# A Mamba-style block on eight cores: the front loads, the signs and the first b rows are rearranged

## The chip, the cores and the metric

The kernel runs on all 8 cores of one Trainium2 chip. The time is the device time of the slowest core, in microseconds (us); the median of several runs is reported, and one execution is recorded by the profiler, on every core. The trace shown here is that of the slowest core unless another is named.

## The reference

Three steps for `x` (4, 512, 512) and a context `ctx` (4, 512, 256), all float32:

```python
z = layernorm(x)                                  # over the last axis, no weights
xi = einsum("ed,bld->bel", in_proj_w, ctx)        # 512 channels, 512 positions
u = silu(causal_conv(xi, conv_w, 4 taps) + conv_b)
x_dbl = einsum("ke,bel->bkl", x_proj_w, u)        # 16 rows dt_lo, 16 rows B, 16 rows C
delta = softplus(dt_proj_w @ dt_lo + dt_proj_b)
A = -exp(A_log)
state = state * exp(delta_t * A) + (delta_t * u_t) * B_t     # for every position t, 16 states a channel
y_t = sum_n(state * C_t)
x1 = x + swapaxes((y + D * u) * silu(z_as_channels))
q = ternary(weight)       # +1, 0, -1 by |w| > 0.7 * mean|row|, with the sign of w
out = x1 + layernorm(x1) @ q.T + bias
```

`z` is read with its 512 rows as the channels and its 512 columns as positions, so a row's mean and variance belong to a channel.

## The kernel before

**Work per core.** Four batches, two halves of the positions: core 2b + h does the 256 own positions of half h of batch b. The 512 channels are four tiles of 128 (`ET` = 4), with channels on partitions. A core of the second half needs the state at its beginning. It doesn't run the scan over the 256 positions before (`BEFORE`); for each channel and state n it sums `early_decay` x `early_drive` over them (`sum_early`), where `early_decay` is exp(-a * reach) and `early_drive` comes from TensorE: du turned, times a diagonal matrix of the B values (`diag_b`, made by `diagonal` from `b_turned` and an identity masked by the half). Then the own 256 positions go through a scan instruction, two states at a time.

**Head.** SyncE loads, in this order, two rows of in_proj weights and context (`w_and_ctx`), `small` (convolution taps, bias, x_proj weights, identity, A_log, mask, D), the other in_proj weights, `w_dt`, and, when those have landed, `w_ff` and the rows of x for the gate. TensorE projects tile by tile (`project_in`), ScalarE makes the last tap with the bias (`tap`), VectorE adds three taps (`add_tap`), ScalarE applies silu (`silu_u`). TensorE sums `x_proj` over the tiles, ScalarE copies the result to `x_dbl`, loads its table for exp and ln, and copies `b_turned`. SyncE writes the B and C rows to DRAM and reads them back spread over all partitions (`b_rows`, `c_rows`, four groups of four states each, in `ROWS_ORDER`). For the first tile delta is made in two pieces: Abs, Exp, Copy + 1 (`e_plus1`), Ln on ScalarE; `log_max`, `round_off`, `make_delta`, `make_du`, `make_reach` on VectorE.

**Ternary weights.** ScalarE takes |w| with a row sum (`absolute`) and the sign (`sign`), VectorE multiplies the sign by |w| > threshold, TensorE turns the blocks and subtracts the row mean (`turn_ternary(k, blocks)`), ScalarE copies the turned bank (`copy_ternary`). Block 0 has a bank of its own (`start`), blocks 1 to 3 share `y_sum`.

**The loop** runs over 64 steps (tile et, state n; 16 steps a tile) in each engine's own program; semaphores join them. A pair is two steps, a group four. Step k on ScalarE: `make_early_decay(k)`, `make_decay(k - 4)`, and what hand-written slots add (`ACT_SLOT`, `ACT_FIRST` for the first tile). On VectorE: `sum_early(k)`, every second step a scan four steps behind, every fourth `start_group`, and delta of the next tile in `DVE_SLOT`. On TensorE per pair: `make_early_drive`, slots for `project_dt` and `turn_du`, the turning in `PE_FIRST`, and the state sums eight pairs behind. On GpSimd per group: `make_drive` (du x b rows) and `weight` (state x c rows); `gate_rstd` ahead of group 3. Each engine runs its instructions in order, so a wait holds up everything behind it. The order in which the first tile's extra work stands is:

```python
ACT_FIRST = {"own_delta": 1, "seed": 2, "ternary": {3: 1, 7: 2, 11: 3}}
PE_FIRST = {"ternary": {1: (1, (2, 3)), 2: (2, (0, 1)), 3: (2, (2, 3)), 5: (3, (0, 1, 2, 3))}}
TAP_ORDER = ((0, 1), (0, 2), (0, 3), (1, 1), (1, 2), (1, 3), (2, 1), (2, 2), (3, 1), (2, 3), (3, 2), (3, 3))
```

Of the kernel before, what the change touches and what calls it, by code (L numbers as in the profile page):

```python
# [35 lines left out]
PN = 2  # L36
# [17 lines left out]
ROWS_ORDER = (("b", 0), ("b", 1), ("c", 0), ("b", 2), ("b", 3), ("c", 1), ("c", 2), ("c", 3))  # L54
# [36 lines left out]
def build(nc, w_and_ctx_h, small_h, w_dt_h, w_ffn, rows, xT, b_ff, out):  # L91
    with ExitStack() as ctx:
# [215 lines left out]
        def _(pool):  # L308
# [7 lines left out]
            def make_drive(group):  # L316
# [85 lines left out]
        def _(act):  # L402
            def tap(e):

                act.wait_ge(s_in_proj[e], 1)
                if e == 0:
                    act.wait_ge(ld_small, 16)
# [117 lines left out]
            for e in range(ET):  # L525
                sign(e)
# [477 lines left out]
```

## Time and profile before

| | |
|---|---|
| median of three runs | 124.01 us (123.91 to 124.73) |
| the profiled execution | 123.91 us, span 122.1 on core 3; the cores' spans go from 119.9 to 122.1 |
| TensorE (PE) busy | 100.6 us, 82% |
| VectorE (DVE) busy | 103.0 us, 84% |
| ScalarE (ACT) busy | 85.1 us, 70% |
| GpSimd (POOL) busy | 82.2 us, 67% |
| DMA | 9.03 MB, 74 GB/s over the span |

A span goes from a core's first to its last instruction; the execution's time lies 1.8 us above the longest span. Busy time is the time in which an engine had an instruction under way; it is a mean over stages with different limits, and for TensorE it contains pipelining. An idle stretch is put down to what ended it last.

### The profile page before, as it was taken

The page shows a single profiled execution, that of the slowest core. Times are in us where ns is not written, and L with a number is a line of the kernel's source. Part 1 is how long each engine was busy: PE and PEld are TensorE (multiplying, and loading weights), DVE is VectorE, ACT ScalarE, POOL GpSimd, SP SyncE. Part 2 cuts the span into 40 slices and gives each one's busy share as a digit, 9 for nine tenths or more (in the row PEclk, how much of TensorE's full clock was granted, in tenths as well). Part 3 has the DMA queues.
Part 4 walks back from the last instruction along what each step waited for, and adds up shares of the span by engine and source line. Part 5 has one row for each costly group of instructions (what it writes and reads, how often), then busy time and mean ns, then how long its engine had stood idle before and what let it go on. Part 6 is the DMA issues. An engine that isn't in the chain of part 4 may idle for free. (4 is left out here: it accounts for less than half of the span.)

```text
span 122.1 us, 1578 instructions; the slowest of 8 cores (119.9 to 122.1 us)
## 1 busy us (share of the span) xinstructions
PE 100.6 (82%) x436; PEld 71.5 (59%) x436; DVE 103.0 (84%) x266; ACT 85.1 (70%) x197; POOL 82.2 (67%) x55
## 2 busy tenths in 40 slices
PE   6759988895999745997826999966899999999880
PEld 6314532494787534855524585844678788777530
DVE  2027981999969999995799999999999999999881
ACT  4024649995899769999997999961999897021110
POOL 0044000099592899999999999998999985565300
PEclk9999999999999999999999999999999999999999
DMA  3933892019989993000000000000000000000004
GB/s 99 198 126 62 250 281 94 11 21 146 309 118 251 404 255 139 0 0 5 0 0 0 0 3 0 0 3 0 0 0 3 5 0 0 3 0 0 0 0 172
DMA packets 3947, 9.03 MB, mean 74 GB/s; under 512 B 305, under 2 KB 1233, under 8 KB 3938
## 3 DMA queue, kind: packets, MB, share of 16 engines
q1 hardware_dynamic: 3938, 8.93, 27.6%
q8 instruction: 3, 0.05, 0.2%
q14 instruction: 6, 0.05, 0.1%
HBM read 8.37 MB, written 0.56 MB: 73 GB/s over the span
## 5 line engine op out<-in xcount | busy, mean ns | idle before, releaser
L626 PE MATMUL early_drive<-diag_b,duT 128*128 128x256 f32 x128 | 33.5, 388 | 10.7 <-DVE early_decay L809 8.6
L325 POOL TENSOR_TENSOR drive<-du,b_rows 128x1024 f32<-128x1024 f32 x16 | 38.2, 2397 | 4.3 <-DMA b_rows<-bc_scratch 3.8
L626 PEld LDWEIGHTS early_drive<-diag_b,duT 128*128 128x128 f32 x128 | 23.1, 190 | 17.0 <-DVE early_decay L809 10.1
L470 ACT ACTIVATE decay<-own_delta,a_pos 128x256 f32<-128x256 f32 x64 | 29.6, 465 | 4.6 <-DVE weighted L830 4.0
L647 PE MATMUL y_sum<-weighted,small 128*128 128x256 f32 x128 | 32.0, 381 | 0.7 <-POOL weighted L339 0.7
L456 ACT ACTIVATE early_decay<-reach,a_pos 128x256 f32<-128x256 f32 x64 | 31.8, 499 | 0.0
L339 POOL TENSOR_TENSOR weighted<-weighted,c_rows 128x1024 f32<-128x1024 f32 (+1 forms) x13 | 28.4, 2188 | 4.1 <-DVE weighted L830 4.1
L830 DVE TENSOR_TENSOR_SCAN weighted<-decay,drive 128x512 f32<-128x512 f32 x24 | 29.2, 1217 | 0.0
L647 PEld LDWEIGHTS y_sum<-weighted,small 128*128 128x128 f32 x128 | 23.9, 190 | 6.9 <-issue 2.2
L809 DVE SCALAR_TENSOR_TENSOR early_decay<-early_decay,early_drive 128x256 f32<-128x256 f32 x64 | 25.7, 412 | 2.3 <-ACT early_decay L456 2.1
L753 DVE SCALAR_TENSOR_TENSOR conv<-decay,small,conv 128x511 f32<-128x511 f32 (+2 forms) x9 | 6.6, 747 | 7.4 <-ACT conv L408 7.2
L830 DVE TENSOR_TENSOR_SCAN decay<-decay,drive 128x512 f32<-128x512 f32 x8 | 9.8, 1225 | 0.1
L379 POOL TENSOR_SCALAR neg_mean_w<-row_sum 128x4 f32<-128x4 f32 x1 | 0.2, 223 | 13.4 <-DVE abs_w L891 13.4
L809 DVE DVE_READ_ACCUMULATOR early_decay<-early_decay,early_drive 128x1 f32 x64 | 8.9, 139 | 0.0
L408 ACT ACTIVATE conv<-decay,small 128x512 f32<-128x512 f32 x3 | 2.3, 778 | 8.3 <-PE decay L590 8.3
L590 PE MATMUL decay<-w_and_ctx 128*128 128x512 f32 x12 | 6.0, 622 | 2.2 <-DMA w_and_ctx<-in_w_and_ctx 2.2
L441 ACT ACTIVATE own_delta<-proj 128x255 f32<-128x255 f32 x4 | 1.5, 383 | 7.0 <-DVE reach L798 6.3
L311 POOL TENSOR_TENSOR diag_b<-masked_ident,b_turned 128x1024 f32<-128x1024 f32 x3 | 5.6, 1896 | 0.4 <-ACT b_turned L532 0.4
L843 DVE TENSOR_TENSOR weighted<-decay,c_rows 128x512 f32<-128x512 f32 x8 | 5.6, 699 | 0.1
L375 POOL TENSOR_SCALAR masked_ident<-small 128x128 f32<-128x128 f32 x1 | 0.6, 611 | 7.3 <-DMA small<-in_small 7.3
L590 PEld LDWEIGHTS decay<-w_and_ctx 128*128 128x128 f32 x12 | 2.1, 193 | 5.6 <-DMA w_and_ctx<-in_w_and_ctx 4.2
L690 PE MATMUL proj<-u,small 128*48 128x512 f32 x8 | 4.2, 611 | 0.9 <-ACT u L413 0.8
(110 smaller groups left out, 145.7 us busy)
## 6 DMA issues: line engine op xcount, KB each, us to landing
b_rows<-bc_scratch SPq DMA_DIRECT2D x4, 512.0 KB, 10.7
c_rows<-bc_scratch SPq DMA_DIRECT2D x4, 512.0 KB, 14.8
w_ff<-in_w_ffn SPq DMA_DIRECT2D x1, 1024.0 KB, 8.3
gate<-in_rows SPq DMA_DIRECT2D x1, 1024.0 KB, 10.6
w_and_ctx<-in_w_and_ctx SPq DMA_DIRECT2D x2, 320.0 KB, 4.5
x1T<-in_xT SPq DMA_DIRECT2D x1, 512.0 KB, 18.0
out<-x1b SPq DMA_DIRECT2D x2, 256.0 KB, 2.1
w_and_ctx<-in_w_and_ctx SPq DMA_DIRECT2D x1, 384.0 KB, 6.5
```

The costliest lines, as they stand in the source:

```text
L311: pool.tensor_tensor(diag_b[:, g], masked_ident[:].unsqueeze(1).unsqueeze(1).broadcast_to([P, CH, GN, P]), b_turned[:, :, g * GN:(g + 1) * ...
L325: pool.tensor_tensor(drive[:, group % DRIVE_RING], du[:, et % 2, BEFORE:].unsqueeze(1).broadcast_to([P, GN, OWN]), b_rows[:, g * GN:(g + 1 ...
L339: pool.tensor_tensor(slot, slot, c_rows[:, g * GN + first:g * GN + last, :], ALU.mult).then_inc(s_pool_weighted, 1)
L456: act.activation(early_decay[:, k % EARLY_RING, :], reach[:, et % 2, :], ACT.Exp, scale=a_pos[:, et, n:n + 1]).then_inc(s_early_decay, 1)
L470: last = act.activation(decay[:, pair % DECAY_RING, half:half + OWN], own_delta[:, et % 2, :], ACT.Exp, scale=a_pos[:, et, n:n + 1])
L590: last = pe.matmul(in_banks[e], w_in[e][:, k, :], cT[:, k, :], start=(k == 0), stop=(k == KM - 1))
L626: last = pe.matmul(early_drive[:, pair % 2, c * PN * P:(c + 1) * PN * P], duT[:, et % 2, c, :], diag_b[:, g, c, j:j + PN, :].rearrange("p ...
L647: last = pe.matmul(y_sum[:, 0:OWN], ident, weighted[:, group % WEIGHTED_RING, pair % PG * PN + i, :], start=False, stop=(p == NP - 1 and i ...
L753: dve.scalar_tensor_tensor(conv[:, e, k:], in_banks[e][:, 0:L - k], taps[:, e, DC - 1 - k:DC - k], conv[:, e, k:], ALU.mult, ALU.add).then ...
L809: dve.scalar_tensor_tensor(faded, faded, 1.0, driven, ALU.mult, ALU.mult, accum_out=start[:, k:k + 1]).then_inc(s_start, 1)
L830: dve.tensor_tensor_scan(state, decay[:, pair % DECAY_RING, :], drive[:, group % DRIVE_RING, j:j + PN, :].rearrange("p n t -> p (n t)"), 0 ...
L843: dve.tensor_tensor(weighted[:, group % WEIGHTED_RING, j:j + PN, :], decay[:, pair % DECAY_RING, :].rearrange("p (n t) -> p n t", n=PN), c ...
```

## The change

- The front loads become one array, loaded in three column ranges: (in_proj weights of tile 0, taps, bias, context of the positions before), (own context, weights of tile 1), (weights of tiles 2 and 3, and the rest of `small`). Both halves of the context carry three columns of the positions ahead of them. `w_ff` is issued when the first range has landed, the gate rows when `w_ff` has.
- Tile 0 is projected, tapped and convolved in two halves of 256 positions.
- The signs move from ScalarE to GpSimd as half signs (w >= 0, less 0.5); the copy of the ternary block doubles them. ScalarE's order of `absolute`, `silu_u` and `tap` changes: `absolute(0)` ahead of `silu_u(1)` and `tap(3)`, `absolute(3)` ahead of `silu_u(3)`.
- The table for exp and ln is loaded ahead of the copy to `x_dbl`. `ln_e` goes ahead of `e_plus1`, `a_pos` between the pieces.
- The b rows of group 0 are spread over the partitions by TensorE (`spread_b0`, a column of the identity as weights) and copied by ScalarE (`copy_b0`) after `copy_own_delta(0)`. Their DMA goes.
- The turning of ternary block 0 begins ahead of the loop and ends in it; all four blocks share `y_sum`, so each waits for the copy of the one before. The copies stand at steps 2, 5, 8, 13.
- The fourth `diagonal` moves from VectorE to GpSimd, behind `make_drive(0)`. Half of the gate's statistics moves into step 3 of the loop, the seed to step 10.
- The numbers of matmuls that only keep TensorE running change.

```diff
...
-ROWS_ORDER = (("b", 0), ("b", 1), ("c", 0), ("b", 2), ("b", 3), ("c", 1), ("c", 2), ("c", 3))
+ROWS_ORDER = (("b", 1), ("c", 0), ("b", 2), ("b", 3), ("c", 1), ("c", 2), ("c", 3))
...
+FRONT_PARTS = {"w_in0": KM * P, "taps": ET * DC, "conv_bias": ET, "ctx0": KM * (DC - 1 + BEFORE),
+               "ctx1": KM * (DC - 1 + OWN), "w_in1": KM * P,
+               "w_in2": KM * P, "w_in3": KM * P, "w_x": ET * (DR + 2 * DS), "ident": P, "a_log": ET * DS, "mask": 1,
                "d_skip": ET}
+FRONT_LOADS = ("w_in0", "ctx1", "w_in2")
...
-WARM_UP, KEEP_WARM, WARM_TO_X_DBL = 6, 4, 7
+WARM_UP, KEEP_WARM, WARM_TO_X_DBL = 8, {"ctx1": 3, "u2": 1, "u3": 4}, 3
...
-ACT_FIRST = {"own_delta": 1, "seed": 2, "ternary": {3: 1, 7: 2, 11: 3}}
+ACT_FIRST = {"own_delta": 1, "copy_b0": 1, "seed": 10, "ternary": {2: 0, 5: 1, 8: 2, 13: 3}}
...
+DVE_FIRST = {"stats": 3}
+PE_FIRST = {"ternary": {0: (0, (2, 3)), 1: (1, (0, 1)), 2: (1, (2, 3)), 3: (2, (0, 1)), 4: (2, (2, 3)),
+                        6: (3, (0, 1, 2, 3))}}
+HALVED = 1
+TAP_ORDER = (*((e, half, k) for e in range(HALVED) for half in range(2) for k in range(1, DC)),
+             (1, 0, 1), (1, 0, 2), (1, 0, 3), (2, 0, 1), (2, 0, 2), (3, 0, 1), (2, 0, 3), (3, 0, 2), (3, 0, 3))
...
-        in_banks = [decay[:, 0, :], decay[:, 1, :], decay[:, 2, :], early_drive[:, 0, :]]
+        half_banks = [[decay[:, 0, :], early_drive[:, 1, :]]]
+        in_banks = [None, decay[:, 1, :], decay[:, 2, :], early_drive[:, 0, :]]
...
-        ternary_banks = [start[:]] + [y_sum[:]] * (ET - 1)
+        ternary_banks = [y_sum[:]] * ET
+        b0_banks = [decay[:, i, :] for i in range(PG)]
...
+            for i, loaded in enumerate(ld_front):
+                cols = slice(bounds[i], bounds[i + 1])
+                sp.dma_start(front[:, cols], front_h[:, cols]).then_inc(loaded, 16)
             sp.dma_start(w_dt[2 * DS:, :], w_dt_h).then_inc(ld_w_dt, 16)
-            sp.wait_ge(ld_w_rest, 16)
+            sp.wait_ge(ld_first, 16)
             sp.dma_start(w_ff[:], w_ffn.rearrange("(e p) i -> p e i", p=P)).then_inc(ld_ff, 16)
+            sp.wait_ge(ld_ff, 16)
             sp.dma_start(gate[:], rows.rearrange("(e p) l -> p e l", p=P)).then_inc(ld_rows, 16)
...
+                if group == 0:
+                    pool.wait_ge(s_b0_copied, PG)
+                elif et == 0:
                     pool.wait_ge(ld_b[g], 16)
...
+            pool.wait_ge(ld_ff, 16)
+            for e in range(ET):
+                pool.tensor_scalar(half_sign[:, e, :], w_ff[:, e, :], 0.0, 0.5, ALU.is_ge, ALU.subtract).then_inc(s_half_sign, 1)
             pool.wait_ge(s_ternary, ET)
...
+                if group == 0:
+                    diagonal(NG - 1)
...
+                if k == 0:
+                    act.wait_ge(s_b0_copied, PG)
...
+            def copy_b0():
+                for i in range(PG):
+                    act.wait_ge(s_b0_spread, i + 1)
+                    act.activation(b_rows[:, PN * i:PN * (i + 1), :].rearrange("p n t -> p (n t)"), b0_banks[i],
+                                   ACT.Copy).then_inc(s_b0_copied, 1)
...
-            tap(0)
+            tap(0, 0)
+            tap(0, 1)
             tap(1)
             silu_u(0)
             tap(2)
+            absolute(0)
             silu_u(1)
             tap(3)
-            absolute(0)
             absolute(1)
             silu_u(2)
             absolute(2)
+            absolute(3)
             silu_u(3)
-            absolute(3)
-            for e in range(ET):
-                sign(e)
+            act.preload_act_table_set("natural_log_exp_and_others")
             act.wait_ge(s_x_proj, 1)
...
+            def spread_b0():
+
+                for n in range(GN):
+                    last = pe.matmul(b0_banks[n // PN][:, n % PN * OWN:(n % PN + 1) * OWN],
+                                     ident[0:DS, n:n + 1].broadcast_to([DS, P]), x_dbl[0:DS, BEFORE:],
+                                     start=True, stop=True)
+                    if n % PN == PN - 1:
+                        last.then_inc(s_b0_spread, 1)
...
-                if k > 1 and blocks[0] == 0:
+                if k > 0 and blocks[0] == 0:
                     pe.wait_ge(s_ternary_copied, k)
...
+            pe.wait_ge(ld_first, 16)
+            project_in(0, 0)
+            keep_warm(y_sum, KEEP_WARM["ctx1"])
+            pe.wait_ge(ld_second, 16)
+            project_in(0, 1)
+            project_in(1)
+            pe.wait_ge(ld_third, 16)
+            for e in range(2, ET):
+                project_in(e)
...
-            pe.wait_ge(s_b_copied, 1)
-            turn_ternary(0, range(ET))
-            turn_ternary(1, (0, 1))
+            spread_b0()
+            turn_ternary(0, (0, 1))
             turn_du(0)
...
-            gate_moments(range(ET))
+            gate_stats_of(range(0, ET // 2))
...
-                if et == 0 and n == DVE_FIRST["diagonal"]:
-                    dve.wait_ge(s_b_copied, 1)
-                    dve.wait_ge(s_mask, 1)
-                    diagonal(NG - 1)
+                if et == 0 and n == DVE_FIRST["stats"]:
+                    gate_stats_of(range(ET // 2, ET))
+                    gate_moments(range(ET))
...
```

## Rows read from the trace of the kernel before

**Rows 1.** Spans of the cores, and their mean granted clock.

```profile
core 3: 122.1 us, clock 1.000
...
core 7: 119.9 us, clock 0.972
```

**Rows 2.** Timeline of core 7, loop's beginning (start, us, engine, line, operation).

```profile
29.01 2.89 DVE L758 TENSOR_TENSOR diag_b<-masked_ident,b_turned 128x1024 f32<-128x1024 f32 x1
```

**Rows 3.** Timeline of core 3, 0 to 20 us (in brackets: idle before, releaser).

```profile
6.56 1.12 PE L590 MATMUL decay<-w_and_ctx 128*128 128x512 f32 x2 [0.96 <-DMA w_and_ctx<-in_w_and_ctx]
7.71 0.61 POOL L375 TENSOR_SCALAR masked_ident<-small 128x128 f32<-128x128 f32 x1 [7.28 <-DMA small<-in_small]
...
8.30 2.35 POOL L377 TENSOR_SCALAR diag_d<-small 128x128 f32<-128x128 f32 x4
...
8.62 3.70 PE L590 MATMUL decay<-w_and_ctx 128*128 128x512 f32 x8 [0.94 <-DMA w_and_ctx<-in_w_and_ctx]
...
10.65 0.78 ACT L408 ACTIVATE conv<-decay,small 128x512 f32<-128x512 f32 x1 [2.15 <-PE decay L590]
...
11.46 3.76 DVE L753 SCALAR_TENSOR_TENSOR conv<-decay,small,conv 128x511 f32<-128x511 f32 x5 [0.60 <-ACT conv L408]
...
16.91 0.63 ACT L485 ACTIVATE abs_w<-w_ff 128x512 f32<-128x512 f32 x1 [1.81 <-DMA w_ff<-in_w_ffn]
...
19.29 0.61 ACT L413 ACTIVATE u<-conv 128x512 f32<-128x512 f32 x1
```

**Rows 4.** DMA issues (KB each, us from issue to landing): core 3, then core 7.

```profile
w_ff<-in_w_ffn SPq DMA_DIRECT2D x1, 1024.0 KB, 8.3
...
w_ff<-in_w_ffn SPq DMA_DIRECT2D x1, 1024.0 KB, 5.4
```

**Rows 5.** Timeline of core 3, 20 to 32 us.

```profile
20.42 2.17 ACT L489 ACTIVATE sign_w<-w_ff 128x512 f32<-128x512 f32 x4
...
21.14 0.75 DVE L891 SCALAR_TENSOR_TENSOR abs_w<-abs_w,threshold,sign_w 128x512 f32<-128x512 f32 x1 [0.42 <-ACT sign_w L489]
...
22.50 0.57 ACT L529 ACTIVATE x_dbl<-proj 48x512 f32<-48x512 f32 x1
23.09 1.28 ACT L530 ACT_TABLE_LOAD   x1
...
23.84 2.47 DVE L862 BATCH_NORM_STATS2 gate_stats<-gate 128x6 f32<-128x512 f32 x4
...
24.62 0.59 ACT L420 ACTIVATE e_abs<-proj 128x512 f32<-128x512 f32 x1
...
24.66 5.60 POOL L311 TENSOR_TENSOR diag_b<-masked_ident,b_turned 128x1024 f32<-128x1024 f32 x3 [0.43 <-ACT b_turned L532]
...
25.69 0.42 ACT L430 ACTIVATE e_plus<-e_abs 128x257 f32<-128x257 f32 x1
...
26.50 0.41 DVE L766 SCALAR_TENSOR_TENSOR proj<-proj,ln_e 128x257 f32<-128x257 f32 x1
...
31.38 1.25 DVE L758 TENSOR_TENSOR diag_b<-masked_ident,b_turned 128x1024 f32<-128x1024 f32 x1
```

**Rows 6.** Timeline of core 3, 29 to 45 us, the loop's first tile.

```profile
29.18 0.90 ACT L456 ACTIVATE early_decay<-reach,a_pos 128x256 f32<-128x256 f32 x2
...
31.10 0.50 ACT L456 ACTIVATE early_decay<-reach,a_pos 128x256 f32<-128x256 f32 x1
...
31.91 5.26 POOL L325 TENSOR_TENSOR drive<-du,b_rows 128x1024 f32<-128x1024 f32 x2 [1.64 <-DMA b_rows<-bc_scratch]
...
32.33 0.58 ACT L493 ACTIVATE ternary<-y_sum 128x512 f32<-128x512 f32 x1
...
33.02 1.12 PE L599 MATMUL proj<-x_dbl,w_dt 17*128 17x512 f32 x2
...
35.06 1.03 PE L626 MATMUL early_drive<-diag_b,duT 128*128 128x256 f32 x4
...
36.35 0.49 ACT L456 ACTIVATE early_decay<-reach,a_pos 128x256 f32<-128x256 f32 x1
```

More of the change, by code:

```diff
@@ L102, in build @@
         bc_dram = nc.dram_tensor("bc_scratch", [2 * DS, OWN], F32).ap()
-        w_and_ctx = sb("w_and_ctx", [P, KM, DI + L])
-        small = sb("small", [P, SMALL])
+        front = sb("front", [P, FRONT])
         w_dt = sb("w_dt", [2 * DS + DR + 1, DI])
-        cT = w_and_ctx[:, :, P:P + L]
-        w_in = [w_and_ctx[:, :, 0:P]] + [w_and_ctx[:, :, L + e * P:L + (e + 1) * P] for e in range(1, ET)]
         def part(name):
-            first = sum(list(SMALL_PARTS.values())[:list(SMALL_PARTS).index(name)])
-            return small[:, first:first + SMALL_PARTS[name]]
+            return front[:, front_at(name):front_at(name) + FRONT_PARTS[name]]
+        cT = front[:, front_at("ctx0"):front_at("ctx0") + KM * (2 * (DC - 1) + L)].rearrange("p (h k t) -> p k h t", h=2, k=KM)
+        w_in = [part(f"w_in{e}").rearrange("p (k c) -> p k c", k=KM) for e in range(ET)]
         ident = part("ident")
@@ L561, in _ @@
                         copy_own_delta(0)
+                    if n == ACT_FIRST["copy_b0"]:
+                        copy_b0()
                     if n == ACT_FIRST["seed"]:
@@ L682, in _ @@
             keep_warm(proj, WARM_UP)
-            for e in range(ET):
-                project_in(e)
-            pe.wait_ge(ld_small, 16)
-            for e in range(ET):
-                if e < 2:
-                    keep_warm(y_sum, KEEP_WARM)
+            pe.wait_ge(ld_first, 16)
[7 more added lines that the diff above has]
+                project_in(e)
+            for e in range(ET):
+                keep_warm(y_sum, KEEP_WARM.get(f"u{e}", 0))
                 pe.wait_ge(s_u, e + 1)
@@ L882, in _ @@
             dve.memset(own_delta[:, :, 0:1], -FAR).then_inc(s_fill, 1)
-            for e, k in TAP_ORDER:
-                add_tap(e, k)
+            for e, half, k in TAP_ORDER:
+                add_tap(e, half, k)
             dve.wait_ge(s_abs_w, ET)
@@ L961, in _ @@
                                          ALU.add).then_inc(s_out, 1)
-_INS = ["w_and_ctx", "small", "w_dt", "w_ffn", "rows", "xT", "b_ff"]
+_INS = ["front", "w_dt", "w_ffn", "rows", "xT", "b_ff"]
 def kernel(x, ctx_1024, L0_xattn_in_proj_w, L0_xattn_conv_w, L0_xattn_conv_b, L0_xattn_x_proj_w,
@@ L985 @@
              "ident": np.eye(P, dtype=np.float32), "a_log": by_tile(L0_xattn_A_log), "d_skip": by_tile(L0_xattn_D)}
+    for e in range(ET):
+        parts[f"w_in{e}"] = by_contraction(w_inT[:, e * P:(e + 1) * P])
     w_dt = np.concatenate([np.asarray(L0_xattn_dt_proj_w).T, np.asarray(L0_xattn_dt_proj_b)[None]], axis=0)
@@ L991 @@
         before = ctx_1024[b, 0:BEFORE] if half else np.zeros((BEFORE, DM), np.float32)
-        w_and_ctx = np.concatenate([w_inT[:, 0:P], before.T, ctx_1024[b, own].T, w_inT[:, P:]], axis=1)
+        padded = np.concatenate([np.zeros((DC - 1, DM), np.float32), before, ctx_1024[b, own]])
+        parts["ctx0"], parts["ctx1"] = by_contraction(padded[:DC - 1 + BEFORE].T), by_contraction(padded[BEFORE:].T)
         parts["mask"] = np.full((P, 1), half, np.float32)
-        small = np.concatenate([parts[name] for name in SMALL_PARTS], axis=1)
+        front = np.concatenate([parts[name] for name in FRONT_PARTS], axis=1)
         rows = np.concatenate([x[b][:, others], x[b][:, own]], axis=1)
-        arrays = [w_and_ctx, small, w_dt, L0_ffn_weight, rows, x[b, own].T, L0_ffn_bias]
+        arrays = [front, w_dt, L0_ffn_weight, rows, x[b, own].T, L0_ffn_bias]
         maps.append({f"in_{n}": laid(a) for n, a in zip(_INS, arrays)})
```

100 lines of the change are left out of this document (45 added, 55 removed).

## Prediction

> **What bounds the kernel now.** I read the spans of the cores first, then the chain that ended last, then the timelines of the first 45 us. The chain shows a closed loop: VectorE sets the pace from the loop's start, and at the end TensorE runs its sums without a gap. The question for this change, which lies wholly ahead of the loop and in the loop's first channel tile, is what a shift there is worth at the end. The cores answer it. On core 3 VectorE's own `diagonal` begins at 31.38 and the span ends 90.7 us later; on core 7 it begins at 29.01 and the span ends 90.9 us later [rows 1, 2, 5]. So a start earlier by 2.4 brings an end earlier by 2.2: head time counts nearly one for one. The same pair says who paces the first steps. On core 7 that `diagonal` took 2.89 instead of 1.25, and only 0.2 of the 1.64 lost came through. VectorE thus has 1.4 us of slack there; what stands close behind it is ScalarE's queue of `early_decay` and `decay`. Work taken off VectorE there (the `diagonal`) is worth little, work put on ScalarE there is paid.
>
> All sums are made on core 3, the slowest, against the profiled execution: 123.91, that is 1.8 beyond its span of 122.1, and 0.1 under the median of 124.01. One per cent, 1.24 us, is about what a measurement of this kernel can tell from no change.
>
> **Front loads and tile 0 halved.** Before, the second context load (640 KB in all) lets TensorE on at 6.56, `small` (845 KB) lands by 7.71, the rest (1229 KB) by 8.62 [rows 3]. Now the first two ranges hold 802 KB, so the second range lands between 6.6 and 7.7; I take 7.2, nearer to the 845 KB row. The first range (406 KB) and the first half of tile 0 are through before that and cost nothing; their cover is the wait for the second range. Then: half of tile 0 0.93 and tile 1 1.85 (two tiles take 3.70), one `tap` 0.78, handovers 0.1: VectorE begins tile 1 at 10.85, against 11.46 [rows 3]. Nine taps of 0.75 (five take 3.76) end at 17.6. The third range (1263 KB, about 8.7) feeds tile 2 only after tile 1 has left TensorE, so it hides.
>
> One wait is new here: `absolute(0)` needs `w_ff` and now stands ahead of `silu_u(1)` and `tap(3)` on ScalarE; behind them wait VectorE's taps of tile 3. `w_ff` is issued when the first range has landed, near 5, instead of 8.6. From issue to landing it took 8.3 on core 3 and 5.4 on core 7, with the gate rows behind it [rows 4]; so it lands between 10.4 and 13.3, I take 12. VectorE wants `tap(3)` by 10.85 + 3.75 = 14.6, and after the landing come 0.63 + 0.55 + 0.78; the wait costs nothing up to a landing at 12.6, and 0.7 at 13.3.
>
> **Signs, table load, order of the logarithm.** `silu_u(3)` comes behind `silu_u(2)` and two `absolute` of about 0.6 each, so it runs from 17.85 to 18.5 instead of 19.29 [rows 3]. Before, `x_dbl` then waited for the four signs, 2.17, and began at 22.50 [rows 5]. Now ScalarE has the table load in front of it, 1.28 [rows 5], while TensorE's last product over 512 columns needs no more than the 1.12 of a `project_dt` [rows 6]: `x_dbl` begins at 19.8, 2.7 earlier. Before, the table load and two small steps stood between the end of `x_dbl` (23.07) and `e_abs` (24.62), 1.55; now only `project_dt` does, about 1.2, and 0.35 goes. The logarithm in front of the `e_plus` copy saves one copy of 0.42 ahead of `log_max` [rows 5]. Sum: `log_max(0)` at 23.0 instead of 26.50, **3.5 earlier**.
>
> VectorE must be free by then: four products of `abs_w` (0.68 each, 0.75 with the tail) from 18.1 to 20.8, and half of the statistics (2.47 for four) to 22.05 [rows 5]; slack 0.95. GpSimd pays for the signs. Its nearest row is `diag_d`, 0.59 for 128 columns [rows 3]; 512 columns cost between 0.59 and four times that, 2.35. I take 1.5, so the four run from 12 to 18. At 2.35 they end at 21.4, the last product waits and `log_max` comes 0.6 later; so 0 to 0.6, I take 0. The first `diagonal` of GpSimd follows `b_copied` as before and is then still ahead of its reader. The gate rows, now issued when `w_ff` has landed (12), are wanted by 20.8; `w_ff`, of the same size, took 8.3 at worst beside another load, so alone they are there.
>
> With the bounds (second range 6.6 to 7.7, `w_ff` 10.4 to 13.3, signs) the head gains 2.4 to 4.1.
>
> Here a rule speaks against the change. On core 7 the VectorE product with two inputs in SBUF took 2.89, not 1.25, while GpSimd ran `drive` [rows 2, 5]. The Trainium skill, "SBUF — State Buffer", section "Who interferes with whom", says that a VectorE instruction with two SBUF inputs contends with a GpSimd instruction that reads SBUF, and whichever came first blocks the other for its whole length; the trace agrees, with 1.64 lost to a `drive`. By that rule the signs may hold up the products; this is rival C.
>
> **The loop's first tile.** All times here are on the old trace's clock, as if the head had not moved. ScalarE leaves `copy_own_delta(0)` at 31.10 [rows 6]. Now come two `copy_b0` of 0.48 (a copy of that size, the one at 32.33, lets the next instruction start 0.48 later), `early_decay(2)` 0.40 (half of a pair at 0.90, less the tail), and then ternary 0, from 32.46 to 33.04. TensorE may overwrite the one bank left, `y_sum`, only then. Its order from there is: half of ternary 1, about 1.0; pair 2, about 0.9 (1.03 with its tail); `project_dt(1)` and the other half, 2.04 (a `project_dt` began at 33.02 and pair 3, after it and half a turning, at 35.06) [rows 6]. That ends at 37.0, with the result usable at 37.15. ScalarE stands at ternary 1 already at 32.46 + 0.48 + 5 x 0.40 = 34.94. It **waits 2.2 us for TensorE**, and behind it stand `early_decay(6)` and (7), on which VectorE's steps wait. Before, ternary 1 was turned ahead of the loop's second step and ScalarE had it at 32.33; from there to `early_decay(7)` were 4.02, of which 0.48 + 4 x 0.40 fall ahead of `early_decay(6)` or are the copy itself, leaving 1.94. Now it is 37.15 + 0.48 + 1.94 = 39.57 against 36.35 [rows 6]: 3.2 later. By parts: copies of b0 0.96, ternary 0 0.48, the seed moved away -0.43, the wait 2.2. VectorE waited for that very step before, within 0.1, and runs without a gap from then to `reach(1)`; one idle stretch of 0.2 closes. **The loop loses 3.0.** From `reach(1)` on each engine has its old order, all shifted alike, so nothing gives it back. Bounds: with a faster turning and half a `project_dt` hidden 2.4; with copies at their full 0.58 and matmuls at their full tails 3.4.
>
> The rest hides in that wait. The statistics moved into the loop (1.24 and four small) fall where VectorE waits. b0's spread frees `drive(0)` from its DMA (1.64 idle ahead of 31.91) but ties it to `copy_b0` at about 32.1, no earlier; the last `diagonal` on GpSimd (1.9, 5.60 for three) stands ahead of `drive(1)`, which VectorE wants only at its delayed step 8 [rows 5, 6]. The b0 transfer gone brings the other rows earlier. Spread and half a turning on TensorE ahead of the loop end before `du` is there.
>
> **Sum.** 123.91 - 3.5 + 3.0 = 123.4. With the bounds, 123.91 - 4.1 + 2.4 = 122.2 to 123.91 - 2.4 + 3.4 = 124.9.
>
> **Rivals.** A, *the round trip is absorbed*: only ScalarE's own added work counts (0.96 + 0.48 - 0.43 = 1.0), since VectorE later idles some 2 us behind the sigmoids, where a lead could be won back. For it: core 7's loss vanished. Against: that loss was VectorE's, and ScalarE is the late one at the sigmoids too. 123.91 - 3.5 + 1.0 = 121.4. B, *slower*: `w_ff` queues behind the third range, lands late, and `absolute(0)` blocks `tap(3)`. Each us after 12.6 is a us lost; at 14.5, 9.5 from issue (8.3 was seen), the head gains 1.6 and the time is 125.3. It decides from 14.3 on, where the loop's loss exceeds the head's gain by 1.24. For it: core 3's 8.3; against: the gate rows no longer compete. C, *the port*: signs at 2.35 and a collision as on core 7 in the products, 1.64 less the slack 0.95 on top of late signs: the head gains about 2.2, the time is 124.7. D, *head better*: the second range lands as early as its lower end and `w_ff` by 11: gain 4.3, 122.6.
>
> **How the numbers follow.** Forecast 0.45, A 0.25, B 0.14, C 0.06, D 0.10. A and the better ends of D and of the forecast give faster by over 1% 0.32; B and the worst ends 0.18 slower; the rest, 0.50, within 1%. The range takes in A and nearly B: 121.3 to 125.0.
>
> **What would show it.** Right: `log_max(0)` near 23 on the slowest core, `x_dbl` behind the table load near 19.8, no sign on ScalarE; then ScalarE idle about 2 us ahead of ternary 1, released by TensorE, and from `log_max(0)` to `own_delta(1)` some 3 us more than the old 17.2. Wrong: ternary 1 without a wait, or VectorE busy through it (A); an idle ScalarE ahead of `absolute(0)` with `tap(3)` late (B); products of `abs_w` far above 0.75 (C). The forecast fails most easily in the two large terms of opposite sign, each known to about 0.7.

## The result, and the profile after

The changed kernel takes 126.29 us (median of four runs, 126.13 to 126.51) against 124.37 for the kernel before on the same chip: ratio 1.018 [1.014, 1.023], slower by 1.8%. The forecast was 123.4, with a range up to 125.0; the measured time lies above it. The profiled execution of the changed kernel is 126.13, its longest span 124.3. Some executions of these kernels fall into a slower state, in which the cores of one die show a lower granted clock; they are left out of the times and ratios below, and of a profile taken in it only the cores of the other die are read.

First the page of the changed kernel (core 3): span, busy time, and the granted clock in 40 slices of 3.1 us.

```profile
span 124.3 us, 1598 instructions; the slowest of 8 cores (123.1 to 124.3 us)
PE 105.3 (85%) x444; PEld 76.9 (62%) x444; DVE 103.1 (83%) x268; ACT 84.9 (68%) x196; POOL 91.0 (73%) x60
PEclk9999999965799999999996799999999999999999
```

The signs now lie on GpSimd (91.0 busy instead of 82.2). TensorE is busy 4.7 us longer, and in slices 9 to 11, from about 25 to 34 us, its granted clock is down to 0.5 to 0.7, where it was 0.9 or more throughout on core 3 before. The loop starts in that stretch. The cores answer as [rows 1] did before, but now they are nearly alike:

```profile
core 3: 124.3 us, clock 0.959
...
core 7: 123.4 us, clock 0.971
```

The head is next: the timeline of core 3 from 4 to 27 us, answering to [rows 3, 5] (start, us, engine, line, operation; in brackets the idle time before and its releaser).

```profile
4.81 0.39 SPq L299 DMA_DIRECT2D w_ff<-in_w_ffn  x1
...
7.36 1.14 PE L615 MATMUL early_drive<-front 128*128 128x259 f32 x4 [0.61 <-DMA front<-in_front]
...
11.07 3.76 DVE L791 SCALAR_TENSOR_TENSOR conv<-decay,front,conv 128x511 f32<-128x511 f32 x5 [0.41 <-ACT conv L427]
...
13.09 0.63 ACT L506 ACTIVATE abs_w<-w_ff 128x512 f32<-128x512 f32 x1 [0.33 <-DMA w_ff<-in_w_ffn]
13.14 7.61 POOL L392 TENSOR_SCALAR half_sign<-w_ff 128x512 f32<-128x512 f32 x4 [0.94 <-DMA w_ff<-in_w_ffn]
...
15.03 0.75 DVE L791 SCALAR_TENSOR_TENSOR conv<-early_drive,front,conv 128x511 f32<-128x511 f32 x1 [0.20 <-ACT conv L427]
...
18.14 1.16 PE L607 MATMUL y_sum<-ones 128*128 128x128 f32 x8
18.23 0.61 ACT L432 ACTIVATE u<-conv 128x512 f32<-128x512 f32 x1
...
18.86 1.28 ACT L550 ACT_TABLE_LOAD   x1
18.92 1.06 DVE L926 SCALAR_TENSOR_TENSOR abs_w<-abs_w,threshold,half_sign 128x512 f32<-128x512 f32 x1
...
19.23 1.06 PE L725 MATMUL proj<-u,front 128*48 128x512 f32 x2
...
20.32 0.59 ACT L553 ACTIVATE x_dbl<-proj 48x512 f32<-48x512 f32 x1 [0.18 <-PE proj L725]
...
22.25 0.60 ACT L439 ACTIVATE e_abs<-proj 128x512 f32<-128x512 f32 x1 [0.64 <-PE proj L623]
...
23.78 0.43 DVE L798 SCALAR_TENSOR_TENSOR proj<-proj,ln_e 128x257 f32<-128x257 f32 x1 [0.57 <-ACT ln_e L449]
...
25.73 0.69 PE L642 MATMUL decay<-front,du 128*128 128x128 f32 x2 [1.44 <-DVE du L823]
```

The reader sees the chain of the head link by link: `silu_u(3)` at 18.23 (19.29 before), `x_dbl` at 20.32 (22.50), `log_max(0)` at 23.78 (26.50). The head is 2.72 earlier there. The issues and landings, answering to [rows 4], show `w_ff` there at 13.1 (4.81 + 8.3) and the gate rows, issued then, some 7 us later, ahead of the statistics at 21.9:

```profile
w_ff<-in_w_ffn SPq DMA_DIRECT2D x1, 1024.0 KB, 8.3
gate<-in_rows SPq DMA_DIRECT2D x1, 1024.0 KB, 7.1
```

Then the loop's first tile on core 3, answering to [rows 6].

```profile
26.73 0.89 ACT L475 ACTIVATE early_decay<-reach,a_pos 128x256 f32<-128x256 f32 x2
...
26.89 2.07 PE L656 MATMUL early_drive<-diag_b,duT 128*128 128x256 f32 x4 [0.47 <-ACT duT L466]
...
28.41 1.08 ACT L512 ACTIVATE b_rows<-decay 128x512 f32<-128x512 f32 x2
...
29.07 0.42 DVE L841 SCALAR_TENSOR_TENSOR early_decay<-early_decay,early_drive 128x256 f32<-128x256 f32 x1 [1.03 <-PE early_drive L656]
...
29.18 0.63 PE L692 MATMUL y_sum<-front,neg_mean_w 128*128 128x128 f32 x2
...
30.71 0.60 ACT L517 ACTIVATE ternary<-y_sum 128x512 f32<-128x512 f32 x1 [0.82 <-PE y_sum L692]
...
32.48 0.42 DVE L841 SCALAR_TENSOR_TENSOR early_decay<-early_decay,early_drive 128x256 f32<-128x256 f32 x1 [2.54 <-PE early_drive L656]
...
35.95 0.39 PE L692 MATMUL y_sum<-front,neg_mean_w 128*128 128x128 f32 x2
...
36.37 0.60 ACT L517 ACTIVATE ternary<-y_sum 128x512 f32<-128x512 f32 x1 [3.11 <-PE y_sum L692]
```

ScalarE waits for TensorE's turning as forecast, but twice, 0.82 and 3.11. VectorE, too, waits for TensorE in the first steps, 1.03 and 2.54. Pair 0 took 2.07 for the work that took 1.03 in [rows 6], and a turning matmul pair 0.63 at 29.18 where it took 0.39 at 35.95. The windows give the reason: stretches of core 3, after and then before (stretch, length, busy time of each engine, granted clock, DMA).

```profile
24.00:25.00 1.00, 0.29 (x3) 0.09 (x1) 0.86 (x3) 0.97 (x5) 1.00 (x2) 1.00 0.64 172
25.00:26.00 1.00, 0.27 (x2) 0.28 (x2) 0.96 (x3) 0.25 (x1) 1.00 (x2) 0.78 0.82 160
26.00:28.00 2.00, 1.53 (x5) 0.95 (x5) 1.83 (x5) 1.18 (x3) 1.89 (x2) 0.50 0.89 270
...
30.00:32.00 2.00, 2.00 (x8) 1.73 (x7) 0.00 (x0) 1.29 (x4) 2.00 (x2) 0.50 0.95 129
32.00:33.00 1.00, 1.00 (x8) 0.91 (x8) 0.52 (x3) 1.00 (x4) 1.00 (x1) 0.81 1.11 152
```

```profile
24.00:25.00 1.00, 0.62 (x4) 0.37 (x4) 1.00 (x2) 0.99 (x4) 0.56 (x2) 1.00 0.07 20
25.00:26.00 1.00, 1.00 (x12) 1.00 (x11) 1.00 (x3) 0.94 (x3) 1.00 (x1) 1.00 0.00 0
26.00:28.00 2.00, 1.58 (x15) 1.39 (x13) 1.83 (x9) 1.93 (x6) 2.00 (x2) 1.00 0.56 70
```

Before, TensorE turned the first ternary blocks while VectorE made delta. With that work gone from there it is busy 0.29 and 0.27 us in the two us from 24 to 26, and then its clock is at 0.5, the 1.2 GHz level, from 26 to 32: the stretch in which ScalarE now waits for it. On the other cores the clock falls there too, on six of them for half as long.

Two marks carry the account from here: E, the first `early_decay`, and D, `copy_own_delta(1)`. Before, core 3 had E at 29.18 and D at 43.74; after, 26.73 and 45.96. D before and after:

```profile
43.74 0.38 ACT L441 ACTIVATE own_delta<-proj 128x255 f32<-128x255 f32 x1 [1.82 <-DVE reach L798]
```

```profile
45.96 0.38 ACT L460 ACTIVATE own_delta<-proj 128x255 f32<-128x255 f32 x1 [1.16 <-DVE reach L830]
```

So the head gains 2.45 at E, the loop's first tile loses 4.67 (19.23 instead of 14.56 from E to D), and from D to the end are 78.4, as before. On the profiled execution: 123.91 - 2.45 + 4.67 = 126.13, the measured time. On the other cores E to D goes from 14.6 to between 18.2 and 18.7. Their heads gain less than core 3's, 0.1 to 2.3 at E (median of the eight cores 27.88 before, 26.65 after): core 3 had the latest head before, and the slowest core sets the time.

### The profile page after: what moved, and what is told of

The parts are those of the page before. It is cut to its first block and busy times, and to the rows that moved or that the text cites. A ratio compares the mean times of both kernels' runs of the same rounds, so it can differ in the third digit from the quotient of the medians.

```text
span 124.3 us, 1598 instructions; the slowest of 8 cores (123.1 to 124.3 us)
## 1 busy us (share of the span) xinstructions
PE 105.3 (85%) x444; PEld 76.9 (62%) x444; DVE 103.1 (83%) x268; ACT 84.9 (68%) x196; POOL 91.0 (73%) x60
## 5 line engine op out<-in xcount | busy, mean ns | idle before, releaser
L656 PE MATMUL early_drive<-diag_b,duT 128*128 128x256 f32 x128 | 36.3, 410 | 10.0 <-DVE early_decay L841 8.0
L656 PEld LDWEIGHTS early_drive<-diag_b,duT 128*128 128x128 f32 x128 | 24.6, 203 | 17.1 <-DVE early_decay L841 7.7
L677 PE MATMUL y_sum<-weighted,front 128*128 128x256 f32 x128 | 32.8, 389 | 0.5 <-POOL weighted L351 0.5
L677 PEld LDWEIGHTS y_sum<-weighted,front 128*128 128x128 f32 x128 | 24.3, 193 | 6.9 <-POOL weighted L351 2.4
L791 DVE SCALAR_TENSOR_TENSOR conv<-decay,front,conv 128x511 f32<-128x511 f32 (+5 forms) x9 | 5.8, 657 | 5.4 <-ACT conv L427 5.2
L392 POOL TENSOR_SCALAR half_sign<-w_ff 128x512 f32<-128x512 f32 x4 | 7.6, 1927 | 0.9 <-DMA w_ff<-in_w_ffn 0.9
L321 POOL TENSOR_TENSOR diag_b<-masked_ident,b_turned 128x1024 f32<-128x1024 f32 x4 | 7.5, 1894 | 0.0
L689 PE MATMUL y_sum<-front,abs_w 128*128 128x128 f32 x32 | 7.1, 306 | 0.0
L689 PEld LDWEIGHTS y_sum<-front,abs_w 128*128 128x128 f32 x32 | 5.9, 216 | 1.8 <-issue 1.1
L692 PE MATMUL y_sum<-front,neg_mean_w 128*128 128x128 f32 x32 | 6.7, 293 | 0.0
L427 ACT ACTIVATE conv<-decay,front 128x512 f32<-128x512 f32 (+1 forms) x3 | 2.1, 707 | 5.7 <-PE decay L615 5.7
```

The source lines that it names most:

```text
L321: pool.tensor_tensor(diag_b[:, g], masked_ident[:].unsqueeze(1).unsqueeze(1).broadcast_to([P, CH, GN, P]), b_turned[:, :, g * GN:(g + 1) * ...
L392: pool.tensor_scalar(half_sign[:, e, :], w_ff[:, e, :], 0.0, 0.5, ALU.is_ge, ALU.subtract).then_inc(s_half_sign, 1)
L656: last = pe.matmul(early_drive[:, pair % 2, c * PN * P:(c + 1) * PN * P], duT[:, et % 2, c, :], diag_b[:, g, c, j:j + PN, :].rearrange("p ...
L677: last = pe.matmul(y_sum[:, 0:OWN], ident, weighted[:, group % WEIGHTED_RING, pair % PG * PN + i, :], start=False, stop=(p == NP - 1 and i ...
L689: pe.matmul(turned, abs_w[:, e, k * P:(k + 1) * P], ident, start=True, stop=False)
L692: last = pe.matmul(turned, neg_mean_w[:, e:e + 1].broadcast_to([P, P]), ident, start=False, stop=True)
```

## The experiments

E to D and D to the end are read from each core's timeline. Ratios are to the kernel before, timed on the same chip in the same batch.

**1. TensorE kept running ahead of the loop.**

```diff
...
             turn_ternary(0, (0, 1))
+            keep_warm(early_drive[:, 1, :], 7)
             turn_du(0)
+            keep_warm(early_drive[:, 1, :], 2)
...
```

> The changed kernel with matmuls that only keep TensorE running between its half turning and du (7), and behind turn_du (2). Round trip (the forecast's step): ScalarE's wait of 3.1 us for the turning of block 1 shrinks to about 2.2 and no more, since it is set by the order; the time falls by 1.0 to 1.7, to about 125. Clock (rival: TensorE's half clock at the loop's start is the whole of what the loop loses beyond ScalarE's added copies): the granted clock stays at 1.0, the wait all but goes and the time falls by 3, to about 123. Copies (rival: ScalarE's added work alone): no change, 126.3.

125.75 us, ratio 1.016 [1.013, 1.020]. Timeline of core 3, the copies of ternary 0 and 1 and the mark D:

```profile
29.40 0.61 ACT L517 ACTIVATE ternary<-y_sum 128x512 f32<-128x512 f32 x1
...
34.26 0.60 ACT L517 ACTIVATE ternary<-y_sum 128x512 f32<-128x512 f32 x1 [2.30 <-PE y_sum L692]
...
43.85 0.38 ACT L460 ACTIVATE own_delta<-proj 128x255 f32<-128x255 f32 x1 [1.15 <-DVE reach L832]
```

At full clock the first wait is gone and the second is 2.30; E to D is 17.73 on seven cores (and 16.89 on core 7, whose clock still fell). So at full clock the new order of the first tile, the two copies of b rows in it included, costs 17.73 - 14.56 = 3.2 us, and the clock the rest: 0.5 on most cores, 1.5 on core 3. Little of it reaches the end. The clock now falls inside the loop, and D to the end grows to 80.1 on core 3, the slowest. Its windows show the stretch:

```profile
25.00:26.00 1.00, 1.00 (x11) 0.93 (x9) 1.00 (x3) 0.16 (x1) 1.00 (x2) 1.00 0.74 152
40.00:42.00 2.00, 0.29 (x1) 0.32 (x2) 1.97 (x5) 1.97 (x7) 0.00 (x0) 0.77 0.86 134
42.00:44.00 2.00, 2.00 (x7) 1.65 (x7) 2.00 (x4) 0.85 (x3) 1.56 (x7) 0.50 0.55 118
...
46.00:48.00 2.00, 2.00 (x9) 1.82 (x9) 1.52 (x5) 0.79 (x2) 2.00 (x1) 0.52 0.02 6
```

The first line is the us in which the changed kernel had 0.27 of matmul work. Here it is full, and the clock falls at 41.1 instead, in a stretch from 38.9 to 41.7 in which TensorE has nothing to do until VectorE's sums are done.

**2. The copies of blocks 1 and 2 at later steps.**

```diff
-ACT_FIRST = {"own_delta": 1, "copy_b0": 1, "seed": 10, "ternary": {2: 0, 5: 1, 8: 2, 13: 3}}
+ACT_FIRST = {"own_delta": 1, "copy_b0": 1, "seed": 10, "ternary": {2: 0, 7: 1, 11: 2, 13: 3}}
...
-PE_FIRST = {"ternary": {0: (0, (2, 3)), 1: (1, (0, 1)), 2: (1, (2, 3)), 3: (2, (0, 1)), 4: (2, (2, 3)),
+PE_FIRST = {"ternary": {0: (0, (2, 3)), 1: (1, (0, 1)), 2: (1, (2, 3)), 4: (2, (0, 1)), 5: (2, (2, 3)),
...
```

> The changed kernel with the copies of ternary blocks 1 and 2 moved on ScalarE from steps 5 and 8 to 7 and 11, and the turning of block 2 one pair later. Round trip: the wait of 3.1 us ahead of the copy at step 5 goes, early_decay(6) and (7) come some 3 us earlier, and the time falls by 2 to 3, to about 123.8. Clock: the half clock is still there ahead of step 2, so at most 1 us, 125.3. Copies: no change, 126.3.

126.68 and 126.94 us, 1.026 [1.022, 1.030]: no faster than the changed kernel. On cores 0 to 3, E to D shrinks to between 16.3 and 17.0, and the copy of block 1 no longer waits. But D to the end grows, to 79.5 on core 3 and to 81.1 or 81.2 on the three others. Part of that is the last copy, at step 13, which waits for its turning, by 0.6 on core 3 and 1.6 to 2.1 on the others; on core 1:

```profile
48.00 0.60 ACT L517 ACTIVATE ternary<-y_sum 128x512 f32<-128x512 f32 x1 [2.11 <-PE y_sum L692]
```

On cores 0 to 2 the clock falls to 0.5 between 43.4 and 44.9 and stays there until 46.8 to 48.3, while the last block is turned; on core 3 it stays at 1.0 there. Later slots put the wait off; they don't take it away.

**3. The turning put back ahead of the loop.** Block 0 in its own bank, whole, and half of block 1 are turned ahead of `turn_du(0)`, as in the kernel before. All else stays as changed.

```diff
-ACT_FIRST = {"own_delta": 1, "copy_b0": 1, "seed": 10, "ternary": {2: 0, 5: 1, 8: 2, 13: 3}}
+ACT_FIRST = {"own_delta": 1, "copy_b0": 1, "seed": 10, "ternary": {3: 1, 7: 2, 11: 3}}
...
-PE_FIRST = {"ternary": {0: (0, (2, 3)), 1: (1, (0, 1)), 2: (1, (2, 3)), 3: (2, (0, 1)), 4: (2, (2, 3)),
-                        6: (3, (0, 1, 2, 3))}}
+PE_FIRST = {"ternary": {1: (1, (2, 3)), 2: (2, (0, 1)), 3: (2, (2, 3)), 5: (3, (0, 1, 2, 3))}}
...
-        ternary_banks = [y_sum[:]] * ET
+        ternary_banks = [start[:]] + [y_sum[:]] * (ET - 1)
...
-            turn_ternary(0, (0, 1))
+            pe.wait_ge(s_b_copied, 1)
+            turn_ternary(0, range(ET))
+            turn_ternary(1, (0, 1))
             turn_du(0)
...
+            copy_ternary(0)
             copy_duT(0)
...
```

> The changed kernel with the ternary turning as in the kernel before: block 0 and half of block 1 ahead of the loop, block 0 in a bank of its own, its copy ahead of the loop. Round trip: from the first early_decay to copy_own_delta(1) 15.1 us instead of 19.2, the time falls by 4, to about 122.2. Clock: TensorE is busy until du, the clock stays up, also about 122 to 123. Copies: the copy of block 0 alone leaves the loop, 0.5 less, 125.8.

122.34 us, 0.988 [0.985, 0.992]: the same head, and the kernel goes from 1.8% slower to 1.2% faster. The same three instructions as in experiment 1, on core 3:

```profile
24.96 0.60 ACT L516 ACTIVATE ternary<-start 128x512 f32<-128x512 f32 x1
...
29.91 0.60 ACT L516 ACTIVATE ternary<-y_sum 128x512 f32<-128x512 f32 x1
...
41.33 0.38 ACT L459 ACTIVATE own_delta<-proj 128x255 f32<-128x255 f32 x1 [1.40 <-DVE reach L832]
```

Neither copy waits, and E to D is 15.0 on six cores. On cores 5 and 6 the clock fell ahead of the loop all the same; there the copy of block 0 waited (1.29 on core 5) and E came 1 to 2 us later, with E to D at 14.5.

**4 and 5. The b rows of group 0 by DMA, in the changed kernel and in that of experiment 3.**

```diff
-ROWS_ORDER = (("b", 1), ("c", 0), ("b", 2), ("b", 3), ("c", 1), ("c", 2), ("c", 3))
+ROWS_ORDER = (("b", 0), ("b", 1), ("c", 0), ("b", 2), ("b", 3), ("c", 1), ("c", 2), ("c", 3))
...
-                if group == 0:
-                    pool.wait_ge(s_b0_copied, PG)
-                elif et == 0:
+                if et == 0:
...
-                    if n == ACT_FIRST["copy_b0"]:
-                        copy_b0()
...
-            spread_b0()
...
```

> The changed kernel with group 0 of the b rows by DMA again, without spread_b0 and copy_b0. Round trip: ScalarE reaches ternary 0 and with it the whole round trip 1.0 earlier, 125.3. Clock: TensorE has still less to do ahead of du, the half clock comes as early or earlier, 126.3 or more. Copies: the two copies gone are all that the loop loses, 125.3 or less, down to 124.

> The changed kernel with the turning ahead of the loop (as in e3_ahead) and with group 0 of the b rows by DMA. Round trip: with its wait gone, ScalarE's two copies count on their own, first early_decay to copy_own_delta(1) falls from 14.98 to 14.5, the time from 122.3 to about 121.8. Copies hidden (rival): the DMA lands too late for drive(0) on the earlier head, VectorE's first scan waits, no gain, 122.3 or up to 123.

Experiment 4: 125.74 us, 1.017 [1.014, 1.020], the changed kernel's time within its interval; E to D is 18.2 on five cores and up to 19.1. Experiment 5: 121.52 us, 0.975 [0.971, 0.980]; E to D is 14.5 to 14.6 on every core, against 15.0 in experiment 3. The two `copy_b0` cost 0.5 us where nothing covers them. The ratio moves by more, 1.3 points; no core's clock falls ahead of the loop in the profile of experiment 5, as two did in that of experiment 3, but whether that is the rest stays open. In the changed kernel the copies cost nothing: without them ScalarE waits 0.7 to 1.8 for the turning of block 0, against 0 to 0.8 with them.

**6. The turning alone.** The kernel before with the changed kernel's places for turning and copies, and nothing else: experiment 3's edit, the other way round.

```diff
-ACT_FIRST = {"own_delta": 1, "seed": 2, "ternary": {3: 1, 7: 2, 11: 3}}
+ACT_FIRST = {"own_delta": 1, "seed": 2, "ternary": {2: 0, 5: 1, 8: 2, 13: 3}}
...
-        ternary_banks = [start[:]] + [y_sum[:]] * (ET - 1)
+        ternary_banks = [y_sum[:]] * ET
...
-            pe.wait_ge(s_b_copied, 1)
-            turn_ternary(0, range(ET))
-            turn_ternary(1, (0, 1))
+            turn_ternary(0, (0, 1))
             turn_du(0)
...
```

> The kernel before with the ternary turning alone moved into the loop as the change has it (blocks in one bank, copies at steps 2, 5, 8, 13); nothing else changed. Round trip: turned block 1 is there 4.0 us after the copy of block 0, ScalarE waits some 1.7 us, from the first early_decay to copy_own_delta(1) 16.8 instead of 14.6, and up to 1.5 more where TensorE's clock falls: 2.2 to 3.5 slower than before, a ratio of 1.018 to 1.028. Head (rival: the turning hurts only on the earlier head, since b0's copies and the earlier du stand against it): no more than 1.005.

128.46 us, 1.030 [1.023, 1.036]. E to D is 17.9 to 19.2 on the old head. The two copies on core 7, the slowest:

```profile
33.23 0.60 ACT L494 ACTIVATE ternary<-y_sum 128x512 f32<-128x512 f32 x1 [1.38 <-PE y_sum L662]
...
38.81 0.60 ACT L494 ACTIVATE ternary<-y_sum 128x512 f32<-128x512 f32 x1 [3.02 <-PE y_sum L662]
```

The same two waits with nothing else changed, and the clock falls there on every core, as in the changed kernel. Taking the turning out of the changed kernel and putting it into the old one give the same size with opposite sign: this one part is the cause of the slowdown.

**7. The signs back on ScalarE, in the kernel of experiment 3.**

```diff
             silu_u(3)
+            for e in range(ET):
+                act.activation(half_sign[:, e, :], w_ff[:, e, :], ACT.Sign).then_inc(s_half_sign, 1)
             act.preload_act_table_set("natural_log_exp_and_others")
...
-            for e in range(ET):
-                pool.tensor_scalar(half_sign[:, e, :], w_ff[:, e, :], 0.0, 0.5, ALU.is_ge, ALU.subtract).then_inc(s_half_sign, 1)
...
```

> e3_ahead with the signs on ScalarE again, behind silu_u(3) and ahead of the table load. The forecast's head term: x_dbl waits for four signs of 2.17 together and the table load behind them, 2.1 later than in e3_ahead, VectorE is then the later one by little; the time rises from 122.3 to 124.2. Rival: the products on VectorE bound log_max on their own (GpSimd's signs end late), so the signs cost less than 1.

126.31 us, 1.014 [1.009, 1.019], 2.6 points worse than experiment 3. `x_dbl` starts at 21.83 instead of 19.92 (medians of the cores): the signs on GpSimd are worth 1.9 us there. The rest comes with the clock, which falls ahead of the loop on every core, between 23.1 and 25.4. Timeline of core 3:

```profile
22.51 0.23 PE L729 MATMUL start<-front,x_dbl 16*128 16x16 f32 x1 [1.73 <-ACT x_dbl L551]
...
26.89 0.63 PE L691 MATMUL start<-front,neg_mean_w 128*128 128x128 f32 x2
...
29.27 0.60 ACT L513 ACTIVATE ternary<-start 128x512 f32<-128x512 f32 x1 [2.58 <-PE start L691]
```

TensorE waits 1.73 for `x_dbl`, then turns at 0.63 a pair instead of 0.39, `turn_du(0)` queues behind the turning, and E comes at 31.28 instead of 26.35.

**8. Two matmuls instead of four that keep TensorE running ahead of the last `x_proj` product**, in the kernel of experiment 3.

```diff
-WARM_UP, KEEP_WARM, WARM_TO_X_DBL = 8, {"ctx1": 3, "u2": 1, "u3": 4}, 3
+WARM_UP, KEEP_WARM, WARM_TO_X_DBL = 8, {"ctx1": 3, "u2": 1, "u3": 2}, 3
```

> e3_ahead with 2 instead of 4 matmuls that keep TensorE running ahead of the last x_proj product, which stood in that product's way by 0.4 us in the changed kernel's trace. Way: log_max(0) 0.4 earlier, the time 121.9. Clock (rival): TensorE's clock falls ahead of the product, which then costs as much or more, 122.3 to 123.

122.09 us, 0.980 [0.975, 0.986]; the intervals of 3 and 8 overlap. The chain of the head gets 0.28 shorter: from `silu_u(3)` to `log_max(0)` 5.27 instead of 5.55.

**9. The fourth `diagonal` back on VectorE, in the kernel of experiment 3.**

```diff
-DVE_FIRST = {"stats": 3}
+DVE_FIRST = {"stats": 3, "diagonal": 1}
...
-                if group == 0:
-                    diagonal(NG - 1)
...
+                if et == 0 and n == DVE_FIRST["diagonal"]:
+                    dve.wait_ge(s_b_copied, 1)
+                    dve.wait_ge(s_mask, 1)
+                    diagonal(NG - 1)
...
```

> e3_ahead with the fourth diagonal back on VectorE, at step 1 of the loop. The forecast: VectorE has slack there, the diagonal is worth little, 122.3, first early_decay to copy_own_delta(1) 15.0 to 15.1. Rival: on the earlier head it meets GpSimd's drive as on core 7 of the kernel before, 1.25 to 2.9 on a pacing VectorE, 15.5 or more, 123 to 124.

122.27 us, 0.984 [0.976, 0.993]; E to D 14.98, as in experiment 3. Moving it is worth nothing that these runs show.

**10 and 11. Parts of the head, undone in the kernel of experiment 5**: the table load behind the copy to `x_dbl`, and `e_plus1` ahead of `ln_e`.

```diff
-            act.preload_act_table_set("natural_log_exp_and_others")
             act.wait_ge(s_x_proj, 1)
...
+            act.preload_act_table_set("natural_log_exp_and_others")
...
```

```diff
-                act.activation(ln_e[:, cols], e_abs[:, cols], ACT.Ln, bias=1.0).then_inc(s_log, 1)
                 act.activation(e_plus1[:, cols], e_abs[:, cols], ACT.Copy, bias=1.0).then_inc(s_plus_one, 1)
+                act.activation(ln_e[:, cols], e_abs[:, cols], ACT.Ln, bias=1.0).then_inc(s_log, 1)
```

> e5_ahead_b0dma with the table load behind the copy to x_dbl, as in the kernel before. The forecast's term: x_dbl itself comes about 0.2 earlier, e_abs 0.35 later from there, so log_max(0) 0.15 to 0.35 later, 121.8. Rival: the two small steps that stood beside it (b_turned, a_pos) were the delay, and the load behind x_dbl hides under TensorE: 121.5 or less.

> e5_ahead_b0dma with the logarithm behind e_plus1 again. The forecast's term: log_max(0) 0.4 later, the start of the loop 0.4 later, 121.9. Rival: round_off then waits for nothing, the two orders meet again at du and the loop starts at the same time: 121.5.

Table load behind: 121.61 us, 0.978 [0.970, 0.985]; from `silu_u(3)` to `x_dbl` 2.10 as in experiment 5, from `x_dbl` to `log_max(0)` 3.52 against 3.46. `e_plus1` ahead: 121.83 us, 0.979 [0.973, 0.985]; from `x_dbl` to `log_max(0)` 3.76 against 3.46. So in the timelines the table load's place is worth 0.06 us and the order of the logarithm 0.30; the intervals of the times overlap that of experiment 5.

**12. The best of it**: turning ahead of the loop, b rows of group 0 by DMA, and the shorter filler of experiment 8.

> e5_ahead_b0dma with 2 instead of 4 matmuls ahead of the last x_proj product, the two edits that helped together. If they add up: log_max(0) near 23.1, the time 121.0 to 121.5, a ratio of about 0.972 to the kernel before. If they don't (the clock falls ahead of the loop instead): 121.5 or more.

121.27 us (121.00 to 121.39), 0.975 [0.969, 0.981]: faster than both kernels. From experiment 5, whose interval overlaps it, it can't be told apart.

## Why the prediction was wrong, point by point

**The step that failed is the size of the loop's term**: "The loop loses 3.0". The mechanism was right in its place, its engines and its order: ScalarE waits at ternary 1, released by TensorE, and experiments 3 and 6 show that this part alone decides the sign. At full clock the step also had the right size: forecast 3.0 with a wait of 2.2, measured 3.2 with a wait of 2.30 (experiment 1). But it took all durations of TensorE from rows at full clock, and on core 3 the term is 4.67. The missing 1.5 is the clock at its lower level from 26 to 32 us, as experiment 1 shows. The upper bound of 3.4 did not hold, since the bounds came from rows at one clock only. The trace of before had a warning that went unread: the edit takes from TensorE the work that kept it busy from 24.6 to 27.6, and no step of the prediction asked what its clock does then. That the clock can fall was to be seen in the same trace, on cores 1, 2, 5 and 7: at 0.5 for some 7 us, between 42 and 52.

**The head's term was too large as well**: 3.5 forecast at `log_max(0)`, 2.72 measured there and 2.45 at E. The miss of 0.78 falls in three places. `silu_u(3)` began at 18.23, not 17.85: 0.22 from the taps of tile 1 (11.07 instead of 10.85), the rest from the wait for `tap(3)`. From there to `x_dbl` it took 2.09 instead of 1.95: TensorE's filler matmuls from 18.14 stood in front of the last product, which began at 19.23 though `silu_u(3)` had ended at 18.84. From `x_dbl` to `log_max(0)` it took 3.46 instead of 3.2: the table's 0.35 was 0.06, the logarithm's 0.42 was 0.30, the former because `e_abs` waits for TensorE's `project_dt` anyway, until 1.93 after the start of `x_dbl`; with the table behind the copy it began 1.99 after (experiment 10). Another 0.27 goes between `log_max(0)` and E, nearly all of it in `turn_du`, which ran at half clock (0.69 instead of 0.44). Together the two terms are 1.05 + 1.67 = 2.72 us off, the whole distance from 123.41 to 126.13.

**Head time counts one for one**: right. D to the end is 78.3 to 79.0 on every core of both kernels, and of experiments 3 to 12 as well.

**Front loads**: right, with a slip in the units. The second range was there at 7.36 (taken: 7.2). The prediction's 802 and 1263 KB count 1000 bytes each, the rows beside them 1024; on the rows' scale they are 784 and 1234. By that 784 stands at 0.7 of the way from the 640 KB row to the 845 KB row, which gives 7.37. Tile 1's taps began 0.39 earlier than before (11.07 instead of 11.46), not 0.61. No experiment undoes the front loads or the halving of tile 0, so what they bring is read from this trace alone.

**Rival B, `w_ff` late**: it landed at 13.09, 8.3 after its issue, at the upper end given. `absolute(0)` waited 0.33 and VectorE 0.20 for `tap(3)`: the point of decision (14.3) was not reached.

**Signs and rival C**: the four took 7.61, 1.9 each (taken: 1.5, bound 2.35), and ended at 20.75. The fourth began at 18.8, the first product right behind it at 18.92; that product took 1.06, the next two, begun beside the same sign, 0.74 each. VectorE still idled 0.57 ahead of `log_max(0)`, so nothing was lost. The Trainium skill, "SBUF — State Buffer", "Who interferes with whom", says that a VectorE instruction with two SBUF inputs contends with a GpSimd instruction that reads SBUF, and that the port pair the two share is an exclusive lock. By that the first product would have stood still until 20.75, some 1.8; it was 0.3 longer, so the trace does not bear the rule out for this pair. For late signs the prediction has 0.6; its own terms (21.4, a product of 0.75, statistics of 1.24) give 23.4 instead of 23.0, so 0.4. Its lower bound of 2.4 for the head's gain is not its worst cases together either: a landing of `w_ff` at 13.3 and signs of 2.35 alone put `log_max(0)` at 24.7, a gain of 1.8. Neither slip decides here. Rival D falls with the landing of `w_ff`.

**Rival A, the round trip absorbed**: refuted by experiment 6; 3.0% came through.

**The parts costed at nothing**: the last `diagonal` moved cost nothing (experiment 9). The statistics were not moved back by themselves; in experiment 5, which keeps them in the loop, E to D is 14.5, as in the kernel before, so no cost of theirs shows. The copies of b0, costed at 0.96 on ScalarE's path, cost nothing here and 0.5 in the kernel without the wait (experiments 4 and 5).

## What to carry to other kernels

When work is moved off an engine, ask not only who now waits for that work but what the engine did for itself by doing it: here the turning ahead of the loop kept TensorE's clock up for the matmuls on which the loop's start waits, on all cores of experiment 5 and on six of eight in experiment 3. A copy, turn, copy chain between two in-order engines through one bank costs the whole round trip; a second bank and an earlier place made it vanish (3.0%). Cost a term on TensorE at both granted clocks seen in any core's trace when the edit leaves a stretch in which it idles, and let the range take in both.

## What the runs showed of the hardware

- On core 3 TensorE's granted clock fell to 0.5 at 25.6 us, in two us (24 to 26) with 0.29 and 0.27 us of matmul work, and pairs of turning matmuls then took 0.63 instead of 0.39, a pair of `early_drive` 2.07 instead of 1.03. It was back at 1.0 by 33 us.
- Where fillers prevented that fall, another came with the next quiet stretch, at 41 to 48 us on core 3 of experiment 1, and cost up to 1.6 there (D to the end 80.1 instead of 78.5). In experiment 3 a fall at the same place left D to the end at 78.3 to 78.8: its last ternary block had been turned by then (copied at 41.6 on core 3). In the changed kernel the same quiet stretch was followed by a fall on cores 0 and 6 (43.3 to 46.7 and 43.8 to 47.2; D to the end 78.9) and by none on the others. On core 3 the matmul work was 0.01, 0.00 and 0.18 in the three us from 41 to 44, less than in the two us from 24 to 26, in which its clock fell. Why the clock fell there and not here stays open.
- GpSimd needs 1.9 us for the half sign of one 128x512 block, against 0.54 for ScalarE's sign (four took 2.17 in [rows 5]). The move still pays 1.9 us at `x_dbl`, since it takes the signs off the path.
